# Attention steps in a fixed repeating pattern, with the second feed-forward's first weight tiles prepared inside the last head group and part of the second norm on ScalarE

## The diff under test

The built-in model is gone. A fixed string of 78 letters, repeated once for each head group, gives the order: s is a search, k keys, v values, n the joining of maxima, t their turning, o the turning of an output; START says how far each kind is ahead or behind at the start of a period. The reductions write negated maxima at once (in float16), so no negation is left and the joining takes a minimum. The rows of maxima go by two DMAs of two rows for each half, not four of one row. One buffer of probabilities moves, since the weights' tiles now come in earlier: VectorE unpacks tile 0 after the last output but two, and splits it and unpacks tile 1 after the last but one; GpSimd scales tile 0 inside the last group. In the third norm (numbered 2 in the code) ScalarE normalises, VectorE only makes scale and shift, and the projections use four banks, not two; ScalarE splits tile 1 ahead of the norm and its square-root table is loaded ahead of the output's copies.

```diff
--- before.py
+++ after.py
@@ -30,7 +30,7 @@
 DT_BANK = (0, 6, 4, 4)
 TURN_BANK = (2, 4, 4, 4)
 SUB = P // 2
-LN_BANKS = ((0, 1, 4, 5, 0, 1, 0, 1), (0, 1), (0, 1), (0, 1))
+LN_BANKS = ((0, 1, 4, 5, 0, 1, 0, 1), (0, 1), (0, 1, 6, 7), (0, 1))
 LAG = 4
 
 
...
 
         v_ring = [view(kb, TT * GH * 32, f32).rearrange("p (i a d) -> p i a d", i=TT, a=GH) for kb in (172, 176)]
-        p_t = [view(kb, GH * HALF, f32).rearrange("p (a t) -> p a t", a=GH) for kb in (0, 8, 112, 128)]
+        p_t = [view(kb, GH * HALF, f32).rearrange("p (a t) -> p a t", a=GH) for kb in (0, 8, 112, 136)]
         o_tok = view(32, TT * D, f32).rearrange("p (i d) -> p i d", i=TT)
...
         m_row = view(192, T, f16)
-        m_a = view(199, TT * GH, f32).rearrange("p (i a) -> p i a", i=TT)
-        m_b = view(199.25, 4 * GH, f32).rearrange("p (i a) -> p i a", i=4)
+        m_b = view(199.25, 4 * GH, f16).rearrange("p (i a) -> p i a", i=4)
         m_neg = [view(199.5 + h / 8, 4 * GH, f16).rearrange("p (i a) -> p i a", i=4) for h in range(2)]
...
@@ -209,7 +208,7 @@
         def maxima_slot(half, k):
 
             i, key, _, heads = SEARCH[half][k]
-            dst = m_b[:, i - 4, :] if key else m_a[:, i, :]
+            dst = m_b[:, i - 4, :] if key else m_neg[i // 4][:, i % 4, :]
             r, b = heads[0]
             return dst[:, b:GH:2] if len(heads) == 2 else dst[:, 2 * r + b:2 * r + b + 1]
 
@@ -230,91 +229,34 @@
             return [(0, 1)] if 2 * (hi - lo) <= HALF else [(0,), (1,)]
         EXP_TO = list(itertools.accumulate(len(exp_units(half, j)) for _, half, j in STEPS))
         MASK_TO = list(itertools.accumulate(int(on_diagonal(half, j)) for _, half, j in STEPS))
-        TURN_AFTER = 2
-        VALUES_LAG = 2
         RING = 3
 
+        PATTERN = ("sskkssvvnssskktossvsksksssksksnvsskvsks"
+                   "vssksktosksvskssksvskkssvssksvssskvsskv")
+        START = {'s': 36, 'k': 0, 't': 1, 'o': -1, 'v': -2, 'n': 1}
+
         def attention_order():
 
-
-            col, hop, fill = 0.42e-3, 0.1, 0.17
...
-            side, turn = [], []
-            for g in range(NG):
-                for half in range(2):
-                    for k in range(len(SEARCH[half])):
-                        if k == TURN_AFTER:
-                            side, turn = side + turn, []
-                        if g or (half, k) not in EARLY_UNITS:
-                            side.append(("search", g, half, k))
-                    side.append(("negate", g, half))
-                    if g == 0 and half == 0:
-                        side.append(("turn", g, half))
-                    else:
-                        turn = [("turn", g, half)]
-            side += turn
-            pe = dve = act = pool = 0.0
...
-                if side and side[0][0] == "negate":
-                    order.append(side.pop(0))
-                    dve = max(dve, ring[-1]) + (0.35 if order[-1][2] else 0.15)
-                    negated[order[-1][1:]] = dve
-                    continue
-                slot = ring[-RING] + hop if len(ring) >= RING else 0.0
-                choice = []
-                if main and main[0][0] == "keys":
-                    choice.append((max(pe, rows.get(main[0][1:3], 1e9), exps[-2] + hop if len(exps) > 1 else 0.0), 2))
-                elif main:
-                    step = main[0][1:]
-                    choice.append((max(pe, made[step] + hop, masked.get(step, 0.0) + hop, kept[step[:2]] + hop), 2))
-                if side:
-                    choice.append((max(pe, slot, negated[side[0][1:]] + hop if side[0][0] == "turn" else 0.0) - 0.05, 0))
-                if outs:
-                    choice.append((max(pe, slot, outs[0][0] + hop) - 0.1, 1))
-                at, which = min(choice)
...
-                        i, key, w, heads = SEARCH[step[2]][step[3]]
-                        pe = at + 0.05 + len(heads) * (w * 0.6 * col + (0.06 if key + w == P * (i + 1) else 0.0))
-                        cost = 0.07 + len(heads) * w * 1.04e-3
-                order.append(step)
-                dve = max(dve, pe + fill + hop) + cost
-                ring.append(dve)
-                if step[0] == "turn":
-                    rows[step[1:]] = dve + 2.6
+            of_group = {
+                "k": [("keys", half, j, u) for half in range(2) for j in range(4 * half + 4) for u in exp_units(half, j)],
+                "v": [("values", half, j) for half in range(2) for j in range(4 * half + 4)],
+                "s": [("search", half, k) for half in range(2) for k in range(len(SEARCH[half]))],
+                "n": [("negate", half) for half in range(2)],
+                "t": [("turn", half) for half in range(2)],
+                "o": [("out", half) for half in range(2)]}
+            order = []
+            for period in range(-2, NG + 2):
+                taken = dict.fromkeys(of_group, 0)
+                for letter in PATTERN:
+                    steps = of_group[letter]
+                    g, at = divmod(period * len(steps) + START[letter] + taken[letter], len(steps))
+                    taken[letter] += 1
+                    kind, half, *rest = steps[at]
+                    if not 0 <= g < NG or (kind == "search" and g == 0 and (half, *rest) in EARLY_UNITS):
+                        continue
+                    order.append((kind, g, half, *rest))
+                    if kind == "values" and rest[0] == 4 * half + 3:
+                        order.append(("keep", g, half))
             return order
...
@@ -327,7 +269,7 @@
         NB = 2 * DC + DC
         w_words = [view(kb, NB * P, i32) for kb in (156, 162)]
         w_scales = [view(kb, NB * P, f16) for kb in (168, 171)]
-        w_zeros = [view(kb, NB * P // PACK, i32) for kb in (174, 175)]
+        w_zeros = [view(kb, NB * P // PACK, i32) for kb in (180, 181)]
         w_nib = view(182, NB * P, i32)
         w_full = view(80, NB * P, f32)
         z_nib = view(196, NB * P // 2, f16).bitcast(u8)
@@ -446,24 +388,28 @@
             def put_rows(g, half):
                 sp.wait_ge(ring_read, RING_AT["turn", g, half] + 1)
                 cols = slice(half * HALF, (half + 1) * HALF)
-                for b in range(2):
-                    for r in range(2):
-                        sp.dma_start(q_st[64 * b + 48:64 * b + 49, 2 * g + r, cols],
-                                     m_row[2 * r + b:2 * r + b + 1, cols]).then_inc(m_rows[half], 16)
+                for r in range(2):
+                    sp.dma_start(q_st[48:49 + 64:64, 2 * g + r, cols], m_row[2 * r:2 * r + 2, cols]).then_inc(m_rows[half], 16)
+            def load_words(m, slot):
+                sp.dma_start(w_words[slot][:], w1_q[ds(m, 1)].rearrange("m r n -> (m r) n")).then_inc(ld_w1[slot], 16)
+                sp.dma_start(w_zeros[slot][:], w1_z[ds(m, 1), :].broadcast_to([P, NB * P // PACK])).then_inc(ld_w1[slot], 16)
+
+            def load_scales(m, slot):
+                sp.dma_start(w_scales[slot][:], w1_s[ds(m, 1), :].broadcast_to([P, NB * P])).then_inc(ld_w1[slot], 16)
+
+            def load_tile(m, slot):
+                load_words(m, slot)
+                load_scales(m, slot)
             for g in range(NG):
                 for half in range(2):
+                    if g == NG - 1 and half == 1:
+                        sp.dma_start(shift_sb[:], shifts).then_inc(ld_shift, 16)
+                        sp.wait_ge(v_ringed, NG)
+                        load_tile(0, 0)
+                        load_words(1, 1)
                     put_rows(g, half)
-
-            sp.dma_start(shift_sb[:], shifts).then_inc(ld_shift, 16)
-
-            def load_tile(m, slot):
-                sp.dma_start(w_words[slot][:], w1_q[ds(m, 1)].rearrange("m r n -> (m r) n")).then_inc(ld_w1[slot], 16)
-                sp.dma_start(w_scales[slot][:], w1_s[ds(m, 1), :].broadcast_to([P, NB * P])).then_inc(ld_w1[slot], 16)
-                sp.dma_start(w_zeros[slot][:], w1_z[ds(m, 1), :].broadcast_to([P, NB * P // PACK])).then_inc(ld_w1[slot], 16)
-            sp.wait_ge(v_ringed, NG)
             sp.wait_ge(pv_step, STEP_AT[NG - 1, 0, 0])
-            load_tile(0, 0)
-            load_tile(1, 1)
+            load_scales(1, 1)
             with sp.Fori(1, M1 // 2) as k:
                 for u in range(2):
                     sp.wait_ge(w1_nib, 2 * k + u - 1)
@@ -785,7 +731,10 @@
 
 
             def turn_maxima(g, half, n):
-                pe.wait_ge(m_negated, 2 * g + half + 1)
+                if half:
+                    pe.wait_ge(m_joined, g + 1)
+                else:
+                    pe.wait_ge(ring_read, RING_AT.get(("search", g, 0, len(SEARCH[0]) - 1), EARLY - 1) + 1)
                 dst = ps[:, ring_slot(n), :].bitcast(f16)
                 for i in range(4):
                     last = nc.tensor.transpose(dst[0:GH, i * P:(i + 1) * P], m_neg[half][:, i, :], ident_h[:])
@@ -794,7 +743,7 @@
             def keys(g, half, j, pairs, e):
 
                 if j == 0 and pairs[0] == 0:
```

(168 more changed lines are left out.)

39 lines of the change are left out of this document (1 added, 38 removed).

## The computation

```python
def _layernorm(x, axis=-1, eps=1e-05):
    m = jnp.mean(x, axis=axis, keepdims=True)
    v = jnp.var(x, axis=axis, keepdims=True)
    return (x - m) / jnp.sqrt(v + eps)
...
    def _L1_attn_ref(x, wq, wk, wv, wo):
...
        q, k, v = (proj(wq), proj(wk), proj(wv))
        sin, cos = _rope_tables(T, h, x.dtype)
        q = _apply_rope(q, sin, cos)
        k = _apply_rope(k, sin, cos)
        scores = jnp.einsum('bnth,bnsh->bnts', q, k) * (1.0 / math.sqrt(h))
        causal = jnp.tril(jnp.ones((T, T), dtype=bool))
        scores = jnp.where(causal, scores, -jnp.inf)
        attn = jax.nn.softmax(scores, axis=-1)
        out = jnp.einsum('bnts,bnsh->bnth', attn, v)
        out = out.transpose(0, 2, 1, 3).reshape(B, T, C)
        return jnp.einsum('btc,dc->btd', out, wo)

    def _L1_ffn_ref(x, gate_qweight, gate_scales, gate_zeros, ...):
        # w[k,n] = q[k,n]*s[g,n] - (z[g,n]+1)*s[g,n],  g = k // groupsize
...
        gate = x2 @ Wg
        up = x2 @ Wu
        inter = gate * jax.nn.sigmoid(gate) * up
        out = (inter @ Wd).astype(jnp.float16)
...
    x = _layernorm(x + _L0_attn_ref(...))
    x = _layernorm(x + _L0_ffn_ref(...))
    x = _layernorm(x + _L1_attn_ref(...))
    x = _layernorm(x + _L1_ffn_ref(...))
    return x
```

## Where the time went without the edit

| | before |
|---|---|
| median of 3 runs | 896.77 us (892.08 to 897.62) |
| profiled execution, its own time | 895.57 us |
| span of its trace | 893.9 us |
| TensorE (PE) busy | 816.7 us, 91% |
| VectorE (DVE) busy | 643.1 us, 72% |
| ScalarE (ACT) busy | 438.9 us, 49% |
| GpSimd (POOL) busy | 300.5 us, 34% |
| mean granted TensorE clock | 0.967 |

### One profiled run, no edit

One profiled execution on the slowest core, in us unless ns is written; L12 is line 12 of the kernel. 1 busy time (PEld: TensorE's weight loads), 2 busy tenths in 40 slices (PEclk: granted clock), 3 DMA queues, 4 the chain that ended last, 5 costly groups with the idle time before them and its releaser, 6 DMA issues.

```text
span 893.9 us, 19552 instructions
## 1 busy us (share of the span) xinstructions
PE 816.7 (91%) x8137; PEld 381.5 (43%) x8137; DVE 643.1 (72%) x914; ACT 438.9 (49%) x578; POOL 300.5 (34%) x217
## 2 busy tenths in 40 slices
PE   7668787878999999999979999999987999999997
PEld 2434443435444445455533444433423444444443
DVE  4999999996564434445677999999856878776334
ACT  4976675637653311444436666676676233333100
POOL 0699999971010010355411122111122313331000
PEclk9599999999999999999977999999999999999999
DMA  7800000005130000000000000000022113330011
GB/s 226 341 3 3 3 4 2 3 15 183 66 110 1 1 1 0 1 2 1 1 1 2 2 1 2 2 2 1 2 81 93 58 58 115 114 114 0 7 42 47
DMA packets 21937, 38.25 MB, mean 43 GB/s; under 512 B 6993, under 2 KB 12881, under 8 KB 21858
## 3 DMA queue, kind: packets, MB, share of 16 engines
q1 hardware_dynamic: 21858, 37.11, 12.3%
HBM read 34.87 MB, written 2.16 MB: 41 GB/s over the span
## 4 chain that ended last, share of the span: by engine, by line
PE 68%; DVE 17%; issue 5%; POOL 4%; ACT 2%; DMA 1%; SPq 1%; DVEq 0%; POOLq 0%; ACTq 0%
PE ps L869 13%; PE ps L667 11%; PE ps L644 9%; DVE arena L1355 7%; PE ps L896 6%; PE ps L820 6%; DVE arena L1564 6%; PE ps L720 5%; PE ps L756 5%; POOL arena L1207 4%; PE ps L804 3%; PE ps L733 2%; PE ps L760 2%; PE ps L519 1%; PE ps L563 1%
## 5 line engine op out<-in xcount | busy, mean ns | idle before, releaser
L1564 DVE TENSOR_REDUCE arena<-ps 128x1 f32<-128x512 f32 (+3 forms) x320 | 183.7, 630 | 21.5 <-PE ps L760 15.3
L1143 ACT ACTIVATE arena<-ps 128x1024 f32<-128x1024 f32 (+2 forms) x160 | 144.1, 941 | 78.8 <-PE ps L804 78.6
L1207 POOL TENSOR_TENSOR arena<-arena 128x1024 f32<-128x1024 f32 x62 | 153.1, 2496 | 6.5 <-DVE arena L1355 5.5
L1355 DVE TENSOR_TENSOR_SCAN arena<-arena,ps 128x1024 f32<-128x1024 f32 x64 | 142.2, 2270 | 2.9 <-PE ps L563 1.6
L869 PE MATMUL ps<-arena 128*128 128x512 f16 x528 | 114.3, 379 | 1.6 <-DVE arena L1454 1.6
L1256 POOL TENSOR_SCALAR_AFFINE_SELECT arena<-arena 128x512 f32<-128x512 f32 x64 | 40.8, 637 | 186.3 <-ACT arena L1143 186.3
L667 PE MATMUL ps<-arena 128*128 128x512 f16 x448 | 97.5, 379 | 1.5 <-DVE arena L1495 1.5
L756 PE MATMUL ps<-arena 64*128 64x512 f16 (+3 forms) x384 | 97.6, 343 | 0.7 <-DVE arena L1564 0.7
L986 ACT ACTIVATE arena<-arena,negA 128x1024 f32<-128x1024 f32 x64 | 72.8, 1146 | 42.7 <-DVE arena L1355 41.0
L644 PE MATMUL ps<-arena 128*128 128x512 f16 x384 | 88.6, 385 | 5.0 <-DVE arena L1428 3.3
L563 PE MATMUL ps<-arena 64*128 64x64 f16 x3072 | 60.4, 196 | 33.5 <-DVE arena L1355 29.7
(11 more groups left out here) (159 smaller groups left out, 968.6 us busy)
## 6 DMA issues: line engine op xcount, KB each, us to landing
arena<-in_w_q_dram SPq DMA_DIRECT2D x11, 768.0 KB, 4.4
arena<-c_rows SPq DMA_DIRECT2D x16, 512.0 KB, 11.5
arena<-in_w_s_dram SPq DMA_DIRECT2D x11, 384.0 KB, 4.6
arena<-in_x_fm_dram SPq DMA_DIRECT2D x8, 256.0 KB, 4.4
out_dram<-arena SPq DMA_DIRECT2D x8, 256.0 KB, 2.0
arena<-in_wg_dram SPq DMA_DIRECT2D x1, 1792.0 KB, 9.3
arena<-in_wu_dram SPq DMA_DIRECT2D x1, 1792.0 KB, 7.3
arena<-in_wd_dram SPq DMA_DIRECT2D x1, 1792.0 KB, 11.3
```

The lines of the kernel that those rows point to most:

```text
L1143: nc.scalar.activation(dst, src, ACT.Exp, scale=float(HD) ** -0.5).then_inc(exp_done, 1)
L1207: nc.gpsimd.tensor_tensor(hC[i % 4][:], hst[i % 3][:], c_all[:, n, :], ALU.mult).then_inc(hc_done, 1)
L1355: nc.vector.tensor_tensor_scan(hst[i % 3][:], dA[i % 3][:], banks(2 * (i % 2), 2), 0.0, ALU.mult, ALU.add).then_inc(scan_done, 1)
L1564: nc.vector.reduce_max(maxima_slot(half, k), ps[:, ring_bank(n), 0:len(heads) * w].rearrange("p (a w) -> p a w", a=len(heads)), AX).then_i ...
```

## A guess before measuring

The prediction took VectorE's maxima to hold TensorE in each attention group, and VectorE's weight preparation and slow matmuls to cost time behind the loop. Sum: 896.8 - 7.8 - 6 = 883 us, between 873 and 893.

## On the chip

Faster: a run takes 2.3% less time than it did.

| | before | after |
|---|---|---|
| median | 897.19 us (892.08 to 897.73, 4 runs) | 874.96 us (874.17 to 876.1, 4 runs) |
| ratio, with its 95% interval | | 0.9768 (0.9746 to 0.9791) |
| profiled execution, its own time | 895.57 us | 876.1 us |
| span of its trace | 893.9 us | 874.4 us |
| TensorE busy | 816.7 us | 804.1 us |

A forecast was written before the change was run, and what follows sets the result against it.

The forecast's parts named there:

- 7.8 us in the attention loop: Attention loop: about 1.1 us back in each of seven groups, 7 to 8 us, entered in the sum as 7.8 us.
- 6 us behind it: Behind the attention loop: 3.3 + 1.9 = 5.2 us, plus a little from ScalarE's share of the norm, about 6 us.
- The step that failed: Attention loop: one group's expected gain of 1.1 us was counted for seven groups, with no separate first-group term.
- The two DMAs: Attention loop: they shorten the rows' way, but few rows are waited for given the searches' longer lead; no separate size.
- The steady group: Attention loop: VectorE's share falls from 25.2 to about 24.8 us; about half of 2.3 us returns, 1.1 us a group.
- the removed cost: Behind the loop: early weights and four banks remove TensorE's 3.3 us idle and 1.9 us of slow matmuls, 5.2 us.
- The wait for the last tile's low part: Behind attention: this wait stays; no gain was counted for it.
- The last group: End of attention: scores and values run without searches, bound by ScalarE and TensorE, as before; no change.

## Afterwards

### Why the prediction was right in its time and wrong in its parts

The forecast was 883 us, between 873 and 893, and faster; the kernel took 874.96 us, near the lower end. Its sum was made of 7.8 us in the attention loop and 6 us behind it. The traces show 16.4 us up to the end of attention and 3.1 us behind. The loop was put at half of its gain and the part behind it at twice its own, and the two misses partly made up for each other; that the time still fell into the range is partly luck.

**The main cause** is that TensorE no longer stands still for the rows of maxima and for VectorE during attention, in two places. In the first head group 7.55 us were won (44.15 to 36.60 us from the first turning of maxima to the group's last output), mostly, by estimate, because TensorE no longer falls to half clock a second time there (5.1 us less are lost to the clock). In the steady groups a period fell from 27.16 to 25.62 us, which with group 6 makes 10.5 us; 1.7 us of all this are taken off again by a longer stretch ahead of attention, where nothing was changed. Two DMAs in place of four, put alone into the kernel before, took 886.81 us (ratio to the kernel before 0.9909, 0.9881 to 0.9937); the pattern alone took 889.28 us (0.9932, 0.9903 to 0.9960); all but the pattern took 884.7 us (0.9893, 0.9855 to 0.9931).

**The step that failed: the first group was no term at all.** The prediction looked at one steady group and multiplied it. In the first group the kernel before ran TensorE at 1.2 GHz, half its clock, for a second time: the granted clock was 0.50 from 470 to 475 us and 0.59 from 475 to 480, after a stretch of 5 us in which TensorE was busy 3.69 us, waiting for VectorE and for the rows. Over 450 to 480 us the time lost to the clock, 5 us times the sum of (1 - PEclk), was 10.25 us. In the changed kernel it is 5.15 us, and the clock is full from 465 us on. With the pattern alone it is 5.1, with all but the pattern 3.4, and with two DMAs alone 3.45 us; none of them has a second half-clock stretch, and their first groups took 37.19, 37.48 and 38.17 us. The pattern is enough, and so are the two DMAs, so their gains there don't add. With two DMAs alone the first group became 6.0 us shorter. The way of the rows read in the traces, from their turning to the keys, became 1.1 us shorter (4.49 to 3.37 us); by estimate the clock is most of the rest, since it gave 6.8 us back to TensorE, not all of which was on the path. The Trainium skill, in "TensorE: Matmul & The Clock Gate", section "HAM oscillation — how this bites in real kernels", tells of a kernel that fell back to the slow clock at every wait for a DMA; the trace agrees in kind, with 0.75 us of waiting for the rows just ahead of the fall, and waits for VectorE besides. Which of the waits from 463 to 469 us tips it was not isolated: with the searches of this stretch issued twice the first slow stretch became longer and the second shorter, and the kernel took 900.16 us against 895.9, of which most was lost in the last group.

**The two DMAs were priced at nothing, and that was wrong.** The prediction said that few rows are waited for, because the searches lead by more. In the changed kernel TensorE's weight loads indeed wait for them once, 1.3 us in the last group. But with four DMAs put back they wait eight times, 7.1 us in all: the pattern asks for the rows sooner. With the pattern and four DMAs the keys of the second half wait for the last of the DMAs. In the trace of the pattern alone the way from the copy to the keys is 4.46 us, of which the last DMA, from its issue to the keys, is 1.70 us and the rest the copy and three issues ahead of it, of 0.5 to 1.05 us each. In the changed kernel the keys start 3.76 us after the copy and wait for no rows. With four DMAs put back it took 881.38 us, 6.4 us more. In its trace 4.4 us of this lie in attention, 1.5 of them in the five steady groups and 1.5 in the last one, where the clock falls to 0.88 and 0.78 after a wait of 2.0 us for the rows; 1.7 us more lie behind attention, where the clock falls once more. The Trainium skill, in "DMA: Bandwidth & Descriptors", section "Anatomy of one DMA — SWDGE (gpsimd) path", gives about 2.0 us of fixed cost for a DMA that GpSimd issues, whatever its size; here SyncE issues them, and 1.70 us from the last issue to the keys' release is of that order. That cost is paid once on the chain; what the fewer DMAs save is the issues ahead of it.

**The steady group was right in kind and too small in size.** The prediction said that VectorE stands on the chain while TensorE has nothing else to give it, that its share would fall to 24.8 us and that half of the 2.3 us between that and the period would come back, 1.1 us a group. VectorE's share is now 96.98% of 25.62, 24.85 us, so that step held. But the period fell by 1.54 us: VectorE's idle time in a group fell from 2.07 (27.16 less 92.39%) to 0.77 us, and its work took the rest. Of the 1.54 us the pattern alone brought about 0.82 and the missing negations 0.40 in the old order (26.76 us a group with all but the pattern, against 27.16 with two DMAs alone). The last 0.30 are the two DMAs under the pattern (25.92 us on average with four put back); in the old order the same two DMAs changed nothing in a steady group, 27.16 us with and without them.

**Behind attention the removed cost was right, but a new wait was not seen.** The 5.2 us that were to go did go: 3.3 us of idle TensorE and 1.9 us of twelve matmuls at half clock. But the new list ends the projections ahead of the norm, and three tiles still have to go through VectorE and ScalarE with only the gate and up products of the first 512 tokens to fill the time. TensorE idles 2.11 us behind the last projection. The wait for the last tile's low part is 1.40 us, and was 1.56. In all 6.8 us became 3.5, and the stretch became 3.1 us shorter and not 6. Making the low part of tile 3 ahead of the statistics of tile 7 cut the wait to 1.39 us and gave 0.76 us back at the next tile: 876.45 us, no gain. Two more things stay open here. The wait can cost more than its length: behind the same wait the clock fell to half with four DMAs put back and with all but the pattern, and the stretch was 213.3 us in both, not 211.6. And the early weights, the four banks and ScalarE's share of the norm were never tried one by one, so how the 3.1 us divide among them is not shown.

**The last group came out as forecast, partly by luck.** Without searches it takes 19.58 us, before and after, though VectorE and GpSimd now prepare two tiles of weights in it. But before the change TensorE stood idle 1.1 us for the rows there, which the prediction did not count: with two DMAs alone the last group took 18.59 us. So the changed kernel gives back 1.0 us in it; what takes it was not isolated.

### What to carry to other kernels

Look at the first and the last pass of a loop by themselves: a steady pass times their number missed the 7.55 us that lay in the first. Read the granted clock beside the busy time, since an engine at half clock looks busier, not idler. Where a small transfer stands on the chain, count the issues ahead of it before its bytes, and ask again after each change of order who waits for it: the same two DMAs were worth 9.4 us in the old order, mostly in the first group, where the clock no longer fell, and 6.4 us in the new one, by the rows' way and by the falls of the clock behind such waits.

### What the runs showed of the hardware

- Four DMAs of one row (1 KB) and two of two rows differ in packets: from 500 to 600 us the hardware queue of the kernel before has 896 packets, the changed kernel's has 64.

```profile
q1 hardware_dynamic: 896, 0.03, 0.4%
```
```profile
q1 hardware_dynamic: 64, 0.03, 0.1%
```

- The half clock came back behind attention in the changed kernel with four DMAs, after a wait like the changed kernel's own (from the end of the last projection at 693.35 to 695.88 us): its next twelve products took 4.28 us, and the changed kernel's 2.59. In the changed kernel with the old list it came back too: 2.5 us from the end of the last projection (696.89) to the next turning (699.43), then eleven products in 4.06 us. The length of the wait alone thus doesn't decide it.

```profile
693.38 0.70 DVE arena L1658
...
695.88 0.63 PE ps L822 x4
696.51 4.28 PE ps L834 x12
```

- The joining of the maxima, 16 elements a partition, took 0.19 to 0.20 us in the steady groups of the old order and 0.42 to 0.43 us under the pattern, in float32 (the pattern alone) as in float16; in the first group of the old order it took 0.46 us as well. Its data type is therefore not the cause; what is was not tried.
